# The last output chunk of a convolution network with a skewed LSTM, stored in two parts of columns

## The chip, the cores and the metric

The kernel runs on one Trainium2 chip, on 8 cores. Each core takes 2 of the 16 images and works alone; there is no exchange between cores. The metric is the device time in microseconds of the slowest core, as the median of several runs.

## What is computed

The input `x` is 16 images of 32 channels, 256 x 256, in float32. Four layers follow one another, each of the form `x = x + layer(group_norm(x))`: a 3x3 convolution with weights of +1 and -1, a spectral layer (a small corner of the 2D Fourier transform, mixed over channels), a depthwise 3x3 convolution whose taps are predicted from the pooled image, and a diagonal LSTM. Only the last one matters here:

```python
i2s = einsum('oc,bchy->bohy', W2, skewed) + b2
xs = moveaxis(i2s[:, :, :, :w], 3, 0)
def step(carry, xt):
    pc, ph = carry
    ph_shift = jnp.pad(ph, ((0, 0), (0, 0), (1, 0)))[:, :, :-1]
    g = xt + W1_prev @ ph_shift + W1_cur @ ph + b1
    o, f, i = sigmoid(g[:, 0:bo]), sigmoid(g[:, bo:2*bo]), sigmoid(g[:, 2*bo:3*bo])
    nc = f * pc + i * tanh(g[:, 3*bo:4*bo])
    nh = o * tanh(nc)
    return (nc, nh), nh
_, hs = lax.scan(step, (c0, c0), xs)
x = x + moveaxis(hs, 0, -1)
```

The scan has 256 steps, one for each column of the output, and each step needs the hidden state of the step before it.

## The kernel before

`program` (L1479) runs four phases on each core: `conv_phase`, `modes_phase`, `conv_phase` again, and `lstm_phase` (L1095). The change is in `lstm_phase` alone.

In `lstm_phase` the 128 partitions hold 2 images x 32 channels twice: `LOW`, partitions 0 to 63, for rows 0 to 127 of the image, and `HIGH`, partitions 64 to 127, for rows 128 to 255. The image lies in `img` for the whole phase, loaded in five parts by SP (L1220 to 1223). A step t computes column t of all rows that are live by then; from some step on the rows are cut into two chains (L1161) so that the engines can work on one chain while the other waits. In a step TensorE forms the gate sums (L1290), ScalarE evaluates two tanh over the gates (L1311), VectorE forms the new cell in three operations (L1387, L1390, L1393), ScalarE takes its tanh (L1323), VectorE writes the new hidden state into a ring of 8 columns (`hid`, L1403), and ScalarE copies it to the other half, shifted by one row (L1319).

The output is the hidden state plus the image. VectorE computes it in batches of `BATCH` = 4 columns (`output`, L1416), each cut into pieces (L1173) of at most 64 rows of one half. In the last steps a batch has four pieces: two of the low half, then two of the high half. The pieces of batch m are done one in each of the four steps after it (L1458, L1464); those of the last batch, number 63, follow one another after the last step (L1470). The last piece of a batch adds 1 to the semaphore `finished` (L1437). What a piece writes goes into `chunk`, which holds two buffers of `CW` = 32 columns for all 128 rows of both halves; eight chunks (`CHUNKS`) make the image, so chunk 7 holds columns 224 to 255, batches 56 to 63.

`store` (L1213) issues one DMA for each half of a chunk: 64 partitions, 128 rows in each, 32 columns of a row of `out`, which has 256 columns.

```python
to = out[:, :, HALF * half:HALF * (half + 1), CW * n:CW * (n + 1)]
eng.dma_start(to.rearrange("b c h w -> (b c) h w"), chunk[both[half], n % 2]).then_inc(stored[n % 2], 16)
```

SP stores both halves of chunks 0 to 6, each when `finished` has reached 8 times its number plus 8 (L1226) and, where rows of the chunk lie outside the live ones, when these are filled in (L1228). Of the last chunk SP stores the low half and ACT, whose instructions end with L1346 and L1347, the high half, both when `finished` is 64. Last, SP waits for both `stored` semaphores (L1231), 16 for each DMA.

Of the kernel before, what the change touches and what calls it, by code (L numbers as in the profile page):

```python
# [1075 lines left out]
STEPS = W  # L1076
# [3 lines left out]
BATCH = 4  # L1080
# [3 lines left out]
HALF = H // 2  # L1084
PARTS = (0, 9, 32, 64, 96, HALF)
WARM = 20
CW = 32
CHUNKS = STEPS // CW
# [6 lines left out]
def lstm_phase(nc, src, out, stats, wx, wxb, wh, bias):  # L1095
# [6 lines left out]
    with ExitStack() as ctx:  # L1102
        def sb(name, shape):
            return ctx.enter_context(nc.sbuf_tensor(f"{name}_ls", shape, F32))

        def sem(name):
            return ctx.enter_context(nc.semaphore(f"{name}_ls"))
# [5 lines left out]
        chunk = sb("chunk", [P, 2, HALF, CW])  # L1113
# [27 lines left out]
        edge_kept = sem("edge_kept")  # L1141
        finished = sem("finished")
        filled = sem("filled")
        stored = [sem(f"stored{b}") for b in range(2)]

        def rows(t):


            return min(H, T * (t // T + 1) + 1)
# [11 lines left out]
        def chains(t):  # L1161

            return [(0, 0, border(t)), (1, border(t), rows(t))][:1 if t < first_of[1] else 2]

        def done(k, t):

            return t + 1 - first_of[k]

        def grows(t):

            return t > first_of[1] and border(t) > border(t - 1)

        def pieces(m):  # L1173

            live = CW * (BATCH * m // CW + 1)
            return [(half, a, min(a + PIECE, live - HALF * half, HALF))
                    for half in range(2) for a in range(0, min(live - HALF * half, HALF), PIECE)]

        def late(n):

            live, r = CW * (n + 1), 16
            two = [(slice(0, P), a, a + r) for a in range(live, HALF, r)]
            return two + [(HIGH, a, a + r) for a in range(max(live - HALF, 0), min(live, HALF) if n < 4 else HALF, r)]
# [9 lines left out]
        def last_late(n):  # L1193
            return sum(len(late(k)) for k in range(n + 1))
# [14 lines left out]
        both = (LOW, HIGH)  # L1209
        cells = img[:, 0:HALF * WX].rearrange("p (r w) -> p r w", w=WX)  # L1210
        block = ctx.enter_context(nc.Block(name="lstm"))

        def store(eng, n, halves):  # L1213
            for half in halves:
                to = out[:, :, HALF * half:HALF * (half + 1), CW * n:CW * (n + 1)]
                eng.dma_start(to.rearrange("b c h w -> (b c) h w"), chunk[both[half], n % 2]).then_inc(stored[n % 2], 16)

        @block.sync
        def _(sp):
            for k, (a, b) in enumerate(zip(PARTS, PARTS[1:])):  # L1220
                for half in range(2):
                    sp.dma_start(cells[both[half], a:b, PAD:],
                                 src[:, :, HALF * half + a:HALF * half + b].rearrange("b c h w -> (b c) h w")).then_inc(img_loaded[k], 16)
            for n in range(CHUNKS):

                sp.wait_ge(finished, (n + 1) * CW // BATCH)  # L1226
                if late(n):
                    sp.wait_ge(filled, last_late(n))  # L1228
                store(sp, n, range(2) if n < CHUNKS - 1 else range(1))
            for b in range(2):  # L1230
                sp.wait_ge(stored[b], CHUNKS // 2 * 32)  # L1231

        @block.tensor
        def _(pe):
# [65 lines left out]
        @block.scalar  # L1300
        def _(act):

            act.wait_ge(link, 2)
            nc.scalar.activation(root[:], veps[:], ACT.Sqrt).then_inc(root_ready, 1)
            act.wait_ge(cleared, 1)
            nc.scalar.activation(cells[:, :, 0:PAD], ones[:], ACT.Copy, scale=st[:, 0:1]).then_inc(margin_ready, 1)

            def gates(c, t, r0, r1):
                for k in range(2):
                    act.wait_ge(sums_ready[k][c], done(c, t))  # L1310
                    nc.scalar.activation(gate[k][:, r0:r1], sums[:, c, t // BATCH % 2, k, 0:r1 - r0, t % BATCH], ACT.Tanh,  # L1311
                                         bias=bias[:, k:k + 1]).then_inc(gates_ready[k][c], 1)

            def shift(c, t, r0, r1):

                if c == len(chains(t)) - 1 and t + 1 < STEPS:
                    r1 = rows(t + 1)
                act.wait_ge(hid_ready[c], done(c, t) + (c == 0))
                nc.scalar.activation(hid[HIGH, t % RING, r0 + 1:r1 + 1], hid[LOW, t % RING, r0:r1], ACT.Copy).then_inc(shift_ready[c], 1)  # L1319

            def cell_tanh(c, t, r0, r1):
                act.wait_ge(cell_ready[c], done(c, t))
                nc.scalar.activation(tc[:, r0:r1], cell[:, r0:r1], ACT.Tanh, scale=0.5).then_inc(tanh_ready[c], 1)  # L1323

            for t in range(STEPS):
                now = chains(t)
                gates(*now[0][:1], t, *now[0][1:])
                if t > first_of[1] and not grows(t):
                    shift(1, t - 1, *chains(t - 1)[1][1:])
                cell_tanh(0, t, *now[0][1:])  # L1330
                if t % BATCH == 0 and 0 < t <= STEPS - CW:

                    c, t0 = len(chains(t - 1)) - 1, t - BATCH
                    act.wait_ge(hid_ready[c], done(c, t - 1) + (c == 0))
                    if c == 1:
                        act.wait_ge(shift_ready[c], done(c, t - 1))
                    for of, at in ((LOW, rows(t0) - 1), (HIGH, rows(t0))):
                        ins = nc.scalar.copy(edge[of, t0:t], hid[of, t0 % RING:t0 % RING + BATCH, at])  # L1338
                    ins.then_inc(edge_kept, 1)
                if len(now) == 2:  # L1340
                    gates(1, t, *now[1][1:])
                    shift(0, t, *now[0][1:])
                    cell_tanh(1, t, *now[1][1:])
                    if t + 1 == STEPS or grows(t + 1):
                        shift(1, t, *now[1][1:])
            act.wait_ge(finished, STEPS // BATCH)  # L1346
            store(act, CHUNKS - 1, range(1, 2))  # L1347

        @block.vector
        def _(dve):  # L1350
# [7 lines left out]
            for q in range(2 * NB):  # L1358
                ins = v.tensor_copy(st[C * q:C * (q + 1)], stats[C * q:C * (q + 1), q % NB])
# [10 lines left out]
            for half in range(2):  # L1370
                for g in range(NB):
                    here = slice(both[half].start + C * g, both[half].start + C * (g + 1))
                    for k, pair in enumerate(GATES):
                        for a, q in enumerate(pair):
                            ins = v.tensor_scalar(wx[half][here, k, a, g], wxb[here, q], scl[here, 0:1], None, ALU.mult)
# [40 lines left out]
            def output(m, i):  # L1416

                t0, (half, r0, r1) = BATCH * m, pieces(m)[i]
                buf, at, n = t0 // CW % 2, t0 % CW, rows(t0)
                live = min(max(n - HALF * half, r0), r1)  # L1420
                off = HALF * half + half
                h = hid[both[half], t0 % RING:t0 % RING + BATCH].rearrange("p t r -> p r t")
                if i == 0:
                    c = len(chains(t0 + BATCH - 1)) - 1
                    dve.wait_ge(hid_ready[c], done(c, t0 + BATCH - 1) + (c == 0))
                    if at == 0 and t0 >= 2 * CW:
                        dve.wait_ge(stored[buf], 32 * (t0 // CW // 2))
                while PARTS[parts_in.n] < r1:
                    dve.wait_ge(img_loaded[parts_in.n], 32)
                    parts_in.next()  # L1430
                for a, b in ((r0, live), (live, r1)):
                    if a == b:
                        continue
                    of = h[:, a + off:b + off] if b == live else h[:, n - 1 + half:n + half].broadcast_to([NB * C, b - a, BATCH])
                    ins = v.scalar_tensor_tensor(out=chunk[both[half], buf, a:b, at:at + BATCH], in0=of, scalar=0.5,  # L1435
                                                 in1=cells[both[half], a:b, PAD + t0:PAD + t0 + BATCH], op0=ALU.mult, op1=ALU.add)
                if i == len(pieces(m)) - 1:  # L1437
                    ins.then_inc(finished, 1)

            def late_output(n, piece):  # L1440

                of, a, b = piece
                lanes, t0 = of.stop - of.start, CW * n
                dve.wait_ge(edge_kept, (n + 1) * CW // BATCH)
                while parts_in.n < len(PARTS) - 1:
                    dve.wait_ge(img_loaded[parts_in.n], 32)
                    parts_in.next()
                h = edge[of, t0:t0 + CW].rearrange("p (a t) -> p a t", a=1).broadcast_to([lanes, b - a, CW])
                v.scalar_tensor_tensor(out=chunk[of, n % 2, a:b], in0=h, scalar=0.5, in1=cells[of, a:b, PAD + t0:PAD + t0 + CW],  # L1449
                                       op0=ALU.mult, op1=ALU.add).then_inc(filled, 1)  # L1450

            parts_in = Count(0)
            for t in range(STEPS):
                m, tau = t // BATCH, t % BATCH
# [120 lines left out]
```

## Time and profile before

| | us |
|---|---|
| median of 3 runs | 1381.69 |
| lowest and highest run | 1380.05, 1386.1 |
| profiled execution | 1382.3 |
| span of its slowest core, number 6 | 1380.5 |
| spans of its cores | 1369.2 to 1380.5 |

| engine | busy us | share of the span |
|---|---|---|
| TensorE (PE) | 1036.6 | 75% |
| VectorE (DVE) | 831.6 | 60% |
| ScalarE (ACT) | 669.0 | 48% |
| GpSimd (POOL) | 55.6 | 4% |

The span runs from the first to the last instruction of a core. Times within the trace are microseconds from the start of the span of the core that is named, core 6 where none is. Busy shares are means over four phases with different limits, so they say little about the end of the program, which is what the change touches. The DMA share in a table of windows is the mean over the core's 16 DMA engines of the time that packets took in them; it can be over 1, as packets of one engine overlap. SPq and ACTq are the instructions of the sequencers that issue DMAs: their time is that of the issue and not of the transfer.

### The profile page before, as it was taken

The numbers are of one execution on the slowest core, as the hardware profiler recorded it, in microseconds if no ns is written. First come the engines' busy times: TensorE is split into PE (matmuls) and PEld (weight loads), VectorE is DVE, ScalarE is ACT, GpSimd is POOL, SyncE is SP. The second block draws the span as 40 slices with busy tenths as digits, with TensorE's granted clock in tenths as the row PEclk, the third lists the DMA queues.
The fourth block names the chain that finished last, engine by engine and source line by source line (L and its number), as shares of the span: only waits on it lengthen the run. The fifth ranks groups of instructions, "written<-read, shape, count | busy, mean of one in ns | idle before, by whom it ended". The sixth has DMA issues, their size and how long they took to land.

```text
span 1380.5 us, 19179 instructions; the slowest of 8 cores (1369.2 to 1380.5 us)
## 1 busy us (share of the span) xinstructions
PE 1036.6 (75%) x6664; PEld 708.7 (51%) x6664; DVE 831.6 (60%) x2649; ACT 669.0 (48%) x1917; POOL 55.6 (4%) x49
## 2 busy tenths in 40 slices
PE   0499997689599899986766766668887776776772
PEld 0133332367334343345666656667777666666661
DVE  4467333756535453343456565766777777887883
ACT  0144342637085534422333333346776776776773
POOL 0000000044400000000000000000000000000000
PEclk9999999789699999989999999999999999999995
DMA  9597784994792133449930450050500502203106
GB/s 194 110 247 192 192 265 100 257 225 89 140 202 62 46 95 92 98 111 197 198 53 14 48 54 8 1 61 1 62 1 1 62 1 36 27 1 43 20 1 61
DMA packets 240592, 126.58 MB, mean 92 GB/s; under 512 B 139600, under 2 KB 239376, under 8 KB 240464
## 3 DMA queue, kind: packets, MB, share of 16 engines
q1 hardware_dynamic: 228864, 119.00, 44.2%
q0 software_dynamic: 1408, 4.49, 1.3%
q10 hardware_dynamic: 10224, 1.86, 1.0%
q8 instruction: 54, 0.88, 0.3%
q14 instruction: 42, 0.34, 0.1%
HBM read 70.50 MB, written 50.33 MB: 88 GB/s over the span
## 4 chain that ended last, share of the span: by engine, by line
DVE 26%; ACT 13%; PE 10%; issue 4%; DMA 2%; SPq 0%; DVEq 0%
PE sums_ls L1290 8%; ACT gate_ls L1311 7%; DVE ig_ls L1390 6%; DVE cell_ls L1393 6%; DVE hid_ls L1403 6%; DVE fc_ls L1387 5%; ACT tc_ls L1323 4%; DVE chunk_ls L1435 3%; DMA img_ls<-x 2%; PE sums_ls L1275 1%; ACT hid_ls L1319 1%; PE sums_ls L1265 1%; DVE chunk_ls L1449 1%; ACT edge_ls L1338 1%; DVE cell_ls L1413 0%
## 5 line engine op out<-in xcount | busy, mean ns | idle before, releaser
L1290 PE MATMUL sums_ls<-hid_ls,wh 128*128 128x128 f32 (+3 forms) x1568 | 275.3, 299 | 201.5 <-ACT hid_ls L1319 106.9
L1290 PEld LDWEIGHTS sums_ls<-hid_ls,wh 128*128 128x128 f32 x1568 | 211.5, 196 | 258.7 <-DVE hid_ls L1403 140.3
L300 PE MATMUL cps_l<-xb_l,wf_l 128*64 128x512 f32 x744 | 335.3, 605 | 0.0
L1311 ACT ACTIVATE gate_ls<-sums_ls,bias 128x128 f32<-128x128 f32 (+27 forms) x784 | 223.1, 331 | 143.6 <-PE sums_ls L1290 137.0
L1265 PE MATMUL sums_ls<-img_ls,wx 128*128 128x128 f32 (+10 forms) x1344 | 210.8, 274 | 5.2 <-DMA img_ls<-x 5.2
L425 ACT ACTIVATE oc_l<-cps_l,nb_l 128x512 f32<-128x512 f32 x128 | 87.9, 687 | 238.0 <-PE cps_l L300 222.9
L1323 ACT ACTIVATE tc_ls<-cell_ls 64x77 f32<-64x77 f32 (+27 forms) x392 | 108.5, 277 | 169.3 <-DVE cell_ls L1393 169.3
L1265 PEld LDWEIGHTS sums_ls<-img_ls,wx 128*128 128x128 f32 x1344 | 186.7, 195 | 5.5 <-DMA img_ls<-x 4.6
L298 PE MATMUL cps_l<-xa,wf_l 128*64 128x512 f32 x384 | 179.6, 616 | 8.4 <-issue 8.4
L1403 DVE SCALAR_TENSOR_TENSOR hid_ls<-gate_ls,tc_ls 64x93 f32<-64x93 f32 (+27 forms) x512 | 120.6, 235 | 90.6 <-ACT tc_ls L1323 87.2
L586 DVE BATCH_NORM_STATS2 ost_l<-oc_l 128x6 f32<-128x512 f32 x128 | 82.1, 683 | 144.9 <-ACT oc_l L425 144.7
L298 PE MATMUL cps_l<-xa_l,wf_l 128*64 128x512 f32 x384 | 166.1, 593 | 0.0
L1387 DVE SCALAR_TENSOR_TENSOR fc_ls<-gate_ls,cell_ls 64x77 f32<-64x77 f32 (+27 forms) x392 | 94.7, 242 | 100.9 <-ACT gate_ls L1311 92.0
L1275 PE MATMUL sums_ls<-wh 128*128 128x128 f32 x936 | 141.6, 282 | 0.0
L1275 PEld LDWEIGHTS sums_ls<-wh 128*128 128x128 f32 x936 | 122.0, 194 | 0.0
L298 PEld LDWEIGHTS cps_l<-xa_l,wf_l 128*64 128x64 f32 x384 | 51.7, 136 | 106.4 <-issue 99.2
L298 PEld LDWEIGHTS cps_l<-xa,wf_l 128*64 128x64 f32 x384 | 50.6, 140 | 105.3 <-issue 98.5
L1393 DVE SCALAR_TENSOR_TENSOR cell_ls<-fc_ls,ig_ls 64x77 f32<-64x77 f32 (+27 forms) x392 | 95.1, 243 | 13.5
L1390 DVE SCALAR_TENSOR_TENSOR ig_ls<-gate_ls 64x77 f32<-64x77 f32 (+27 forms) x392 | 96.5, 246 | 8.8 <-ACT gate_ls L1311 1.6
L300 PEld LDWEIGHTS cps_l<-xb_l,wf_l 128*64 128x64 f32 x744 | 99.2, 138 | 0.1
L1435 DVE SCALAR_TENSOR_TENSOR chunk_ls<-hid_ls,img_ls 64x256 f32<-64x256 f32 (+10 forms) x208 | 90.9, 456 | 8.4 <-DMA img_ls<-x 5.3
L1319 ACT ACTIVATE hid_ls<-hid_ls 64x128 f32<-64x128 f32 (+15 forms) x272 | 76.8, 283 | 12.0 <-DVE cell_ls L1413 2.1
(173 smaller groups left out, 831.4 us busy)
## 6 DMA issues: line engine op xcount, KB each, us to landing
x<-oc_l SPq DMA_DIRECT2D x252, 128.0 KB, 2.4
out_dram<-chunk_ls SPq DMA_DIRECT2D x15, 1024.0 KB, 14.1
img_ls<-x SPq DMA_DIRECT2D x6, 2048.0 KB, 32.1
xa<-in_x_dram SPq DMA_DIRECT2D x32, 256.0 KB, 11.1
xa_l<-in_x_dram SPq DMA_DIRECT2D x32, 256.0 KB, 7.9
xa<-x SPq DMA_DIRECT2D x8, 1024.0 KB, 7.9
xh_md<-x SPq DMA_DIRECT2D x8, 1024.0 KB, 15.9
xa<-x SPq DMA_DIRECT2D x32, 256.0 KB, 8.1
```

The costliest lines, as they stand in the source:

```text
L298: ins = nc.tensor.matmul(cps[0:2 * C, b], wf[u][:, dw], xa[u][:, k:k + GK, dw:dw + W], **f)
L300: ins = nc.tensor.matmul(cps[2 * C:P, b], wf[u][:, dw], copy_b[:, :, dw:dw + W], **f)
L1265: nc.tensor.matmul(sums[:, c, m % 2, k, a - r0:b - r0], tile(wx[half], k), x, start=a == r0, stop=False, skip_group_check=True)
L1275: nc.tensor.matmul(to, tile(wh, 0), tile(wh, 1), start=alone, stop=alone, skip_group_check=True)
L1290: nc.tensor.matmul(sums[:, c, m % 2, k, 0:width(c, t), tau], tile(wh, k), hid[:, (t - 1) % RING, r0:r0 + width(c, t)], start=False, stop=T ...
L1311: nc.scalar.activation(gate[k][:, r0:r1], sums[:, c, t // BATCH % 2, k, 0:r1 - r0, t % BATCH], ACT.Tanh, bias=bias[:, k:k + 1]).then_inc(g ...
L1323: nc.scalar.activation(tc[:, r0:r1], cell[:, r0:r1], ACT.Tanh, scale=0.5).then_inc(tanh_ready[c], 1)
L1387: v.scalar_tensor_tensor(out=fc[:, now], in0=gate[0][LOW, now], scalar=1.0, in1=cell[:, now], op0=ALU.add, op1=ALU.mult)
L1390: v.scalar_tensor_tensor(out=ig[:, now], in0=gate[0][HIGH, now], scalar=1.0, in1=gate[1][HIGH, now], op0=ALU.add, op1=ALU.mult).then_inc(p ...
L1393: v.scalar_tensor_tensor(out=cell[:, now], in0=fc[:, now], scalar=0.5, in1=ig[:, now], op0=ALU.mult, op1=ALU.add).then_inc(cell_ready[c], 1)
L1403: ins = v.scalar_tensor_tensor(out=h[of, r0 + shift:r1 + shift], in0=gate[1][LOW, now], scalar=1.0, in1=tc[:, now], op0=ALU.add, op1=ALU.mult)
L1435: ins = v.scalar_tensor_tensor(out=chunk[both[half], buf, a:b, at:at + BATCH], in0=of, scalar=0.5, in1=cells[both[half], a:b, PAD + t0:PAD ...
```

## The change

The last chunk is stored in two parts. Columns 0 to 27 of it, batches 56 to 62, are stored by SP, both halves, once `finished` is 63. Columns 28 to 31, batch 63, are stored by SP for the low half, once the second piece of the last batch has added 1 to a new semaphore `low_finished`, and by ACT for the high half, once `finished` is 64. `store` gets the first and the last column as arguments. The loop over chunks ends one sooner, and the final wait for the second `stored` semaphore counts two DMAs more.

```diff
+        low_finished = sem("low_finished")
...
-        def store(eng, n, halves):
+        def store(eng, n, halves, a=0, b=CW):
             for half in halves:
-                to = out[:, :, HALF * half:HALF * (half + 1), CW * n:CW * (n + 1)]
-                eng.dma_start(to.rearrange("b c h w -> (b c) h w"), chunk[both[half], n % 2]).then_inc(stored[n % 2], 16)
+                to = out[:, :, HALF * half:HALF * (half + 1), CW * n + a:CW * n + b]
+                eng.dma_start(to.rearrange("b c h w -> (b c) h w"), chunk[both[half], n % 2, :, a:b]).then_inc(stored[n % 2], 16)
...
-            for n in range(CHUNKS):
+            for n in range(CHUNKS - 1):
 
                 sp.wait_ge(finished, (n + 1) * CW // BATCH)
                 if late(n):
                     sp.wait_ge(filled, last_late(n))
-                store(sp, n, range(2) if n < CHUNKS - 1 else range(1))
+                store(sp, n, range(2))
+            sp.wait_ge(finished, STEPS // BATCH - 1)
+            store(sp, CHUNKS - 1, range(2), 0, CW - BATCH)
+            sp.wait_ge(low_finished, 1)
+            store(sp, CHUNKS - 1, range(1), CW - BATCH, CW)
             for b in range(2):
-                sp.wait_ge(stored[b], CHUNKS // 2 * 32)
+                sp.wait_ge(stored[b], CHUNKS // 2 * 32 + 32 * b)
...
             act.wait_ge(finished, STEPS // BATCH)
-            store(act, CHUNKS - 1, range(1, 2))
+            store(act, CHUNKS - 1, range(1, 2), CW - BATCH, CW)
...
                 if i == len(pieces(m)) - 1:
                     ins.then_inc(finished, 1)
+                elif m == STEPS // BATCH - 1 and pieces(m)[i + 1][0] > half:
+                    ins.then_inc(low_finished, 1)
```

## Rows read from the trace of the kernel before

**Rows 1.** The page: its head, and the chain that ended last by engine.

```profile
span 1380.5 us, 19179 instructions; the slowest of 8 cores (1369.2 to 1380.5 us)
...
DVE 26%; ACT 13%; PE 10%; issue 4%; DMA 2%; SPq 0%; DVEq 0%
```

**Rows 2.** Timeline of the end: start, us, engine, line, out<-in, idle before.

```profile
1356.53 1.19 PE L1290 MATMUL sums_ls<-hid_ls,wh 128*128 128x128 f32 x4 [0.88 <-ACT hid_ls L1319]
...
1358.60 1.19 PE L1290 MATMUL sums_ls<-hid_ls,wh 128*128 128x128 f32 x4 [0.88 <-ACT hid_ls L1319]
1358.79 0.60 DVE L1435 SCALAR_TENSOR_TENSOR chunk_ls<-hid_ls,img_ls 64x256 f32<-64x256 f32 x1
...
1361.53 0.31 ACT L1319 ACTIVATE hid_ls<-hid_ls 64x128 f32<-64x128 f32 x1 [0.35 <-DVE hid_ls L1403]
1361.92 2.19 DVE L1435 SCALAR_TENSOR_TENSOR chunk_ls<-hid_ls,img_ls 64x256 f32<-64x256 f32 x4 [0.43 <-ACT hid_ls L1319]
1364.14 0.60 SPq L1216 DMA_DIRECT2D out_dram<-chunk_ls  x1
1364.15 0.71 ACTq L1216 DMA_DIRECT2D out_dram<-chunk_ls  x1
```

**Rows 3.** Windows of the tail (last columns: PEclk, DMA share, GB/s), and SP's wait.

```profile
1365.25:1365.50 0.25, 0.00 (x0) 0.00 (x0) 0.00 (x0) 0.00 (x0) 0.00 (x0) 0.50 0.04 8
...
1366.00:1368.00 2.00, 0.00 (x0) 0.00 (x0) 0.00 (x0) 0.00 (x0) 0.00 (x0) 0.50 1.43 146
1368.00:1370.00 2.00, 0.00 (x0) 0.00 (x0) 0.00 (x0) 0.00 (x0) 0.00 (x0) 0.50 1.67 132
...
1376.00:1377.00 1.00, 0.00 (x0) 0.00 (x0) 0.00 (x0) 0.00 (x0) 0.00 (x0) 0.50 1.65 174
1377.00:1378.00 1.00, 0.00 (x0) 0.00 (x0) 0.00 (x0) 0.00 (x0) 0.00 (x0) 0.50 1.63 173
...
1379.00:1379.30 0.30, 0.00 (x0) 0.00 (x0) 0.00 (x0) 0.00 (x0) 0.00 (x0) 0.50 0.09 9
...
SPq L1231 <- DMA out_dram<-chunk_ls: 15.3, 1, 15.3
```

**Rows 4.** SP's issues in the timeline and by line, and the page's DMA packets.

```profile
755.48 7.67 SPq L1216 DMA_DIRECT2D out_dram<-chunk_ls  x2
1069.07 6.56 SPq L1216 DMA_DIRECT2D out_dram<-chunk_ls  x2
1267.07 6.63 SPq L1216 DMA_DIRECT2D out_dram<-chunk_ls  x2
...
L1216 SPq DMA_DIRECT2D out_dram<-chunk_ls x15: 595/653/6969, 755.5 to 1364.1; - x15
...
DMA packets 240592, 126.58 MB, mean 92 GB/s; under 512 B 139600, under 2 KB 239376, under 8 KB 240464
```

**Rows 5.** Windows of the pair of stores issued at 1267.07.

```profile
1268.00:1268.40 0.40, 0.40 (x4) 0.40 (x5) 0.13 (x1) 0.24 (x1) 0.00 (x0) 1.00 0.11 19
1268.40:1268.80 0.40, 0.40 (x6) 0.40 (x5) 0.26 (x1) 0.38 (x3) 0.00 (x0) 1.00 1.23 202
1268.80:1269.20 0.40, 0.33 (x3) 0.12 (x2) 0.32 (x2) 0.38 (x3) 0.00 (x0) 1.00 1.21 204
...
1281.00:1281.40 0.40, 0.40 (x5) 0.40 (x5) 0.04 (x2) 0.33 (x2) 0.00 (x0) 1.00 0.31 31
```

**Rows 6.** Timeline of DVE's output pieces, beside that pair and after it.

```profile
1269.70 0.60 DVE L1435 SCALAR_TENSOR_TENSOR chunk_ls<-hid_ls,img_ls 64x256 f32<-64x256 f32 x1
...
1279.30 0.66 DVE L1435 SCALAR_TENSOR_TENSOR chunk_ls<-hid_ls,img_ls 64x164 f32<-64x164 f32 x2
1282.55 0.59 DVE L1435 SCALAR_TENSOR_TENSOR chunk_ls<-hid_ls,img_ls 64x256 f32<-64x256 f32 x1
...
1288.93 0.60 DVE L1435 SCALAR_TENSOR_TENSOR chunk_ls<-hid_ls,img_ls 64x256 f32<-64x256 f32 x1
```

**Rows 7.** A window with loads of 1 KB rows (plain image and constants).

```profile
256.00:257.00 1.00, 0.92 (x9) 0.68 (x7) 0.48 (x1) 0.90 (x2) 0.00 (x0) 1.00 1.10 375
```

**Rows 8.** Cores 3 and 4: spans, and the last issue of SP in each timeline.

```profile
core 3: 1377.5 us, clock 0.944
core 4: 1369.2 us, clock 0.957
...
1359.47 0.60 SPq L1216 DMA_DIRECT2D out_dram<-chunk_ls  x1
...
1354.29 0.60 SPq L1216 DMA_DIRECT2D out_dram<-chunk_ls  x1
```

## The prediction

> **What bounds the kernel now.** I read the page's head and its chain first [rows 1]: the chain that ended last runs through DVE, ACT and PE for nearly all its length, and only the end of the program is touched by the change, so the end is the stage to read. The timeline of that end [rows 2] gives the order on core 6, the slowest: the piece of batch 62 that completes the count 63 of `finished` ends at 1359.39 (1358.79 + 0.60), the last step's shift at 1361.84, the four pieces of batch 63 run from 1361.92 to 1364.11, and at 1364.14 SP and ACT each issue one half of the last chunk. After that no engine computes. The windows of the tail [rows 3] show bytes from 1365.5 to 1379.0, and the span ends at 1380.5. So the tail is 16.4 us: 1.35 from issue to first byte, 13.5 of transfer, 1.5 from the last byte to the end. SP's wait on `stored` is this same stretch, 15.3 us [rows 3]. The tail of the step loop itself is a chain of dependent steps; the change leaves it alone.
>
> What the transfer is made of decides the case. A chunk is 64 partitions x 128 rows x 2 halves = 16,384 pieces of 32 columns, 128 B each, because a row of `out` is 1 KB long and a chunk takes 128 B of it. The page's packet counts agree: 139,600 packets under 512 B, and eight chunks of 16,384 are 131,072 of them [rows 4]. With 16 DMA engines, that is 1,024 descriptors on each. 13.5 us / 1,024 = 13.2 ns for one; at the tail's steady 173 GB/s it is 128 B / (173/16 GB/s) = 11.8 ns, with 1.63 to 1.65 of a packet in flight on an engine [rows 3].
>
> **Part 1: the early store (columns 0 to 27).** SP no longer waits for count 64 but for 63, so it issues at 1359.42 instead of 1364.14: 4.7 us earlier. It issues both halves; before, SP had only one and ACT the other. Seven earlier pairs went out on SP; the six that stand alone in the timeline hold it for 6.6 (1069.07) to 7.7 us (755.48), a second issue alone for up to 6.97 [rows 4]. So SP is held until about 1366.1 to 1367.1. The bytes of such a pair, the one issued at 1267.07, run from 1268.4 to 1281.2, 12.8 us on one queue [rows 5], with the first byte 1.3 us after the issue; so one queue moves a chunk as quickly as two. For 112 B instead of 128 B I take the same 12.8 us, as the number of descriptors is the same. First bytes: 1359.42 + 1.35 = 1360.75. Does the transfer disturb the end of the steps, which now runs beside it? The pair of 1267 ran beside steps: a piece of output comes with each step, and from the one at 1269.70 to that at 1279.30 three steps took 9.60 us with the transfer; from 1282.55 to 1288.93 two took 6.38 without it, 3.20 and 3.19 us a step [rows 6]. I cost that at 0. If the last steps, 2.07 us apart (1356.53 to 1358.60 [rows 2]), were stretched by as much as 0.1 us each, the one and a half that are left would cost under 0.2.
>
> **Part 2: the added wait and the third issue on SP.** `low_finished` is complete at 1361.92 + about 1.1 = 1363.0. SP is still held by its second issue then, so the wait ends before it begins and costs 0; behind it on SP stand only the third issue and the two waits for `stored`. If SP were free at 1360.7 instead, it would wait until 1363.0 and the third issue would still stand ahead of ACT's. ACT waits for count 64 as before, and issues its half at 1364.14 as before, 0.7 us. The increment on one more DVE instruction and the larger count on `stored` cost nothing that a row could show: the DVE instructions and their number stay.
>
> **Part 3: twice the descriptors.** Columns 28 to 31 are 16 B of each row. The third issue and ACT's are 8,192 descriptors of 16 B each, 1,024 more on every DMA engine. The engines do not go idle before these arrive: at 1365.5, when ACT's could start, the early pair has had 4.75 of its 12.8 us. So the work is one sum per engine: 1,024 x 112 B, then (or interleaved) 1,024 x 16 B, and only the price of a 16 B descriptor is open. No row shows a store of 16 B. From below: by bytes it would be 1/8 of 13.2 = 1.65 ns. A straight line is nearer: 1 KB rows move at 375 GB/s at best [rows 7], 43.7 ns each, against 11.8 for 128 B, so 35.6 ps per byte, which leaves 7.8 ns for 16 B (and 11.2 for 112 B, 0.6 us less on the pair). From above, within this reasoning: all of the 13.2 ns that a 128 B descriptor of the last store took. The line comes from loads of a kilobyte, the other end from stores of the same rows to the same tensor, and it is the latter that are nearest; I take 10 ns, between them: 10.2 us.
>
> The Trainium skill (DMA: Bandwidth & Descriptors, "Why small descriptors are slow (HBM only)") gives each packet about 3 cycles on top of one per 32 B. By it 112 B cost as much as 128 B, and 16 B cost 4 cycles against 7, an estimate of 6.8 ns beside the 11.8 of the row; the sum below would be 3.3 us lower by it. No row here shows which is right.
>
> **Sum.** 1360.75 + 12.8 (pair) + 0.7 (the last store took 13.5 where the pair of 1267 took 12.8) + 10.2 = 1384.45 for the last byte, + 1.5 = 1385.95 against 1380.5: **+5.5 us**. What is hidden (4.7 us of transfer beside the last steps) is less than what the second set of descriptors costs. With the line's ends: 1360.75 + 12.2 + 8.0 + 1.5 = 1382.45, +2.0. With equal price at the last store's pace: 1360.75 + 13.5 + 13.5 + 1.5 = 1389.25, +8.8. The profiled execution took 1382.3, 1.8 more than its span, and lies 0.6 over the median of the three runs, 1381.69; I add the difference to the median: 1387.2. The break-even price of a 16 B descriptor, where the change is worth nothing, is (10.2 - 5.5) / 1,024 = 4.6 ns.
>
> **Rival A: bytes count, not descriptors.** Then the whole transfer is as long as before, 13.5 us, and merely starts 4.7 us earlier: 1381.69 - 4.7 = 1377.0, not slower than before. For it: the rate starts at 202 to 204 GB/s and drops to 173 with the same size of packet [rows 3, 5], so something other than a fixed price per descriptor has a say. If that first rate held, 10.1 ns, the gain would be 13.5 - 10.3 + 4.7 = 7.9 us, the lowest end. Against it: 128 B at 173 and 1 KB at 375 GB/s; were bytes all that counts, these would be alike. It decides where 16 B cost less than 4.6 ns. Chance 0.10.
>
> **Rival B: a 16 B write costs more than a 128 B one.** Before, each descriptor wrote a whole 128 B piece that begins at a multiple of 128; now two descriptors of two queues write parts of it, 112 and 16 B. If the memory must read and merge for such a part, 16 B could take longer. No row shows a partial write. For it: the pace of the same 128 B store falls to 132 to 146 GB/s in the first 5 us of the tail without any work on this core's engines [rows 3], and the tails of the cores differ, 14.9 us on core 4 (1354.29 to 1369.2) and 18.0 on core 3 (1359.47 to 1377.5) [rows 8]; so the receiving side sets the pace at times. Against it: 128 B stores show no such penalty beside the steady rate. At twice 13.2 ns: 1360.75 + 13.5 + 27.0 + 1.5 = 1402.75, +22.3: 1404.0; it decides from 13.2 ns up. Chance 0.28. The Trainium skill (DMA: Bandwidth & Descriptors, "Specifications") says that below 512 B the engine does read-modify-write; that holds for 128 B too, so this rule alone does not tell how much worse 16 B are.
>
> **How the numbers follow.** Forecast (a 16 B descriptor costs 7.8 to 13.2 ns, +2.0 to +8.8): 0.62. A: 0.10. B: 0.28. A difference of 0.5% (6.9 us) is about what a measurement of this kernel can tell from no change. In the forecast's case that is passed from 11.4 ns up, a third of its span: 0.18 after weighting to the middle; with all of B that is 0.46 slower. Faster by over 0.5% is only the lowest end of A, 0.02; the rest, 0.52, is the same. The range leaves out the lower part of A (some 0.07) and the upper part of B (some 0.12): 1379 to 1399; the forecast's own is 1383.7 to 1390.5.
>
> **What would show it.** Right: an SP issue of two at about 1359.4 on core 6's clock, holding SP some 7 us, a third at about 1367, ACT's at 1364.1; step times unchanged; 16,384 more packets under 512 B; DMA busy without a gap from 1360.8 until about 1384, with GB/s falling far below 130 in the last 8 to 10 us while the share of the DMA engines stays up; tail from last DVE instruction to the end about 22 us instead of 16.4. Wrong: the last byte before 1379 (A), a low rate lasting past 1388 (B), a pause on the queues between the early pair and the 16 B pieces, or steps after 1360 longer than 2.1 us.

## The result and the profile after

The changed kernel took 1550.24 us (median of 4 runs, 1549.56 to 1554.33) against 1382.66 for the kernel before in the runs beside it: a ratio of 1.1197, with a 95% interval of 1.117 to 1.1224. I had predicted 1387.2, in a range of 1379 to 1399. In some executions of each of these kernels, the one before too, the cores of one die show a lower granted clock and the time is some per cent longer; such times are listed where they occur, but ratios and readings use the others.

The head of the page and its packet counts, for the kernel after:

```profile
span 1549.0 us, 19181 instructions; the slowest of 8 cores (1532.3 to 1549.0 us)
...
DMA packets 257008, 126.58 MB, mean 82 GB/s; under 512 B 156016, under 2 KB 255792, under 8 KB 256880
```

The packets are as forecast: 156,016 - 139,600 [rows 4] = 16,416 more under 512 B, which are the 16,384 and 32 others, and the same 126.58 MB. The end of the timeline of core 1, now the slowest (start, us, engine, line, out<-in):

```profile
1355.16 1.19 PE L1295 MATMUL sums_ls<-hid_ls,wh 128*128 128x128 f32 x4 [0.88 <-ACT hid_ls L1324]
...
1357.24 1.19 PE L1295 MATMUL sums_ls<-hid_ls,wh 128*128 128x128 f32 x4 [0.88 <-ACT hid_ls L1324]
1357.43 0.60 DVE L1440 SCALAR_TENSOR_TENSOR chunk_ls<-hid_ls,img_ls 64x256 f32<-64x256 f32 x1
1358.06 51.04 SPq L1217 DMA_DIRECT2D out_dram<-chunk_ls  x2
...
1360.56 2.21 DVE L1440 SCALAR_TENSOR_TENSOR chunk_ls<-hid_ls,img_ls 64x256 f32<-64x256 f32 x4 [0.43 <-ACT hid_ls L1324]
1362.81 0.71 ACTq L1217 DMA_DIRECT2D out_dram<-chunk_ls  x1
```

Set beside [rows 2], the steps are unchanged: 2.08 us apart, and the last four pieces take 2.21 us where they took 2.19. SP issues its early pair as soon as batch 62 is done (1357.43 + 0.60), 4.75 us before ACT's issue. But the pair holds SP for 51.04 us, where the earlier pairs held it for 6.6 to 7.7 [rows 4]. ACT's issue comes at 1362.81, 1.3 us sooner than on core 6 before, and from there to the end of the span it is 186.2 us instead of 16.4. The difference, 169.8 - 1.3 = 168.5 us, is all that the span has gained (1549.0 - 1380.5). What lies ahead of ACT's issue took as long as before, but for these 1.3 us.

The windows of that tail, on the same core (last three columns: PEclk, DMA share, GB/s), answer to [rows 3]:

```profile
1359.00:1360.00 1.00, 0.00 (x0) 0.00 (x0) 0.59 (x3) 0.48 (x2) 0.00 (x0) 0.50 0.77 113
1360.00:1361.00 1.00, 0.00 (x0) 0.00 (x0) 0.57 (x2) 0.31 (x1) 0.00 (x0) 0.50 1.83 31
1361.00:1362.00 1.00, 0.00 (x0) 0.00 (x0) 0.97 (x3) 0.00 (x0) 0.00 (x0) 0.50 1.12 14
1370.00:1375.00 5.00, 0.00 (x0) 0.00 (x0) 0.00 (x0) 0.00 (x0) 0.00 (x0) 0.50 1.98 8
...
1500.00:1520.00 20.00, 0.00 (x0) 0.00 (x0) 0.00 (x0) 0.00 (x0) 0.00 (x0) 0.50 1.49 17
1520.00:1530.00 10.00, 0.00 (x0) 0.00 (x0) 0.00 (x0) 0.00 (x0) 0.00 (x0) 0.50 1.94 4
1540.00:1549.00 9.00, 0.00 (x0) 0.00 (x0) 0.00 (x0) 0.00 (x0) 0.00 (x0) 0.50 0.22 1
```

Two things are to be seen. The DMA engines are never idle (a share of 1.5 to 2.0 nearly to the end), yet they move 4 to 31 GB/s where they moved 132 to 174. And the fall begins within the second microsecond, at 1360, before ACT's issue at 1362.81 and while SP is still held in its second issue: there is no piece of 16 B yet. So it is not the new small pieces alone that are slow; the pieces of 112 B are, too. The issues by line say the same from SP's side:

```profile
L1217 SPq DMA_DIRECT2D out_dram<-chunk_ls x17: 595/5900/103116, 754.2 to 1409.1; - x17
...
DMA to landing us min/median/max: 8.9/15.3/163.3
```

The third issue of SP, one half in 16 B pieces, starts at 1409.1, when the second at last lets go, and itself holds SP for 103.1 us. The median landing, from a store's issue to its end, is 15.3 us, where the kernel before had 14.3; the loss lies in the four DMAs of the last chunk.

### The profile page after: what moved, and what is told of

Its sections match the earlier page's. It is cut to its first block, busy times and chain, and to the rows that moved or that the text cites. A ratio compares the mean times of both kernels' runs of the same rounds, so it can differ in the third digit from the quotient of the medians.

```text
span 1549.0 us, 19181 instructions; the slowest of 8 cores (1532.3 to 1549.0 us)
## 1 busy us (share of the span) xinstructions
PE 1035.7 (67%) x6664; PEld 707.7 (46%) x6664; DVE 831.3 (54%) x2649; ACT 669.7 (43%) x1917; POOL 54.7 (4%) x49
## 2 busy tenths in 40 slices
DMA packets 257008, 126.58 MB, mean 82 GB/s; under 512 B 156016, under 2 KB 255792, under 8 KB 256880
## 4 chain that ended last, share of the span: by engine, by line
DVE 23%; ACT 12%; PE 9%; issue 4%; DMA 2%; SPq 0%; DVEq 0%
PE sums_ls L1295 7%; ACT gate_ls L1316 6%; DVE ig_ls L1395 5%; DVE hid_ls L1408 5%; DVE cell_ls L1398 5%; DVE fc_ls L1392 4%; ACT tc_ls L1328 4%; DVE chunk_ls L1440 2%; DMA img_ls<-x 2%; ACT hid_ls L1324 1%; PE sums_ls L1280 1%; PE sums_ls L1270 1%; DVE chunk_ls L1456 1%; ACT edge_ls L1343 1%; DVE cell_ls L1418 0%
## 5 line engine op out<-in xcount | busy, mean ns | idle before, releaser
L1398 DVE SCALAR_TENSOR_TENSOR cell_ls<-fc_ls,ig_ls 64x77 f32<-64x77 f32 (+27 forms) x392 | 95.1, 243 | 13.5
## 6 DMA issues: line engine op xcount, KB each, us to landing
out_dram<-chunk_ls SPq DMA_DIRECT2D x14, 1024.0 KB, 12.8
```

The costliest lines, as they stand in the source:

```text
L1398: v.scalar_tensor_tensor(out=cell[:, now], in0=fc[:, now], scalar=0.5, in1=ig[:, now], op0=ALU.mult, op1=ALU.add).then_inc(cell_ready[c], 1)
```

## The experiments

Four theories stood after the trace, of why a piece, the part of one row that one descriptor moves, is slow. T1: it covers only a part of what the memory writes at once. T2: only small pieces are slow, and hold up the others. T3: the two parts of one 128 B stretch collide. T4: the source is no longer one run in a partition of `chunk`. A piece that begins or ends inside what T1 calls a whole is called cut below. In the runs with a profile alone, the beginning of the tail differs by up to 14 us between executions, so I read them by the tail: from the first issue of the last chunk's store that is named to the end of the span.

**Only the early store, and only the late one.** Each leaves the other out, with its columns of `out`; the counts that SP waits for at the end go down to match. Edits against the changed kernel:

```diff
-            sp.wait_ge(low_finished, 1)
-            store(sp, CHUNKS - 1, range(1), CW - BATCH, CW)
+            sp.wait_ge(finished, STEPS // BATCH)
...
-            act.wait_ge(finished, STEPS // BATCH)
-            store(act, CHUNKS - 1, range(1, 2), CW - BATCH, CW)
...
```

```diff
-            sp.wait_ge(finished, STEPS // BATCH - 1)
-            store(sp, CHUNKS - 1, range(2), 0, CW - BATCH)
...
```

Expected of the early one alone: 

> Leaves out columns 28 to 31 of the last chunk: only the early store of 112 B pieces is made, and no 16 B ones. T1 (partial pieces: a piece of 112 B at the start of a 128 B stretch of out is slow by itself, as the last 16 B of it are only a part of what the memory writes at once): the 16,384 pieces keep a mean of 100 ns or more each per DMA engine, the time stays above 1460 us. T2 (size: only the 16 B pieces are slow and hold up the 112 B ones that share the engines with them): the pair of 112 B takes about 13 us from 1360, and the end is set by the last step: about 1376 to 1380 us. T3 (collision: 112 B and 16 B pieces of one 128 B stretch, on two queues at once, get in each other's way): as T2, 1376 to 1380 us. T4 (the source: pieces of 112 B out of 128 B are no longer one run in a partition of chunk): as T1, above 1460 us.

Expected of the late one alone: 

> Leaves out columns 0 to 27 of the last chunk: only the 16 B pieces of columns 28 to 31 are stored. T1 (partial pieces): 16 B are a part as well, the 16,384 pieces cost about as much as the 112 B ones, some 90 ns or more each on a DMA engine: above 1450 us. T2 (size): also slow, above 1450 us, and here with the whole loss of the change, about 1545 us. T3 (collision): fast, 8 to 13 ns each, 1377 to 1383 us. T4 (the source): as T1, above 1450 us. My prediction's reasoning (a 16 B piece costs 7.8 to 13.2 ns): 1377 to 1382 us.

Measured in the profiled executions: 1474.11 us with the early store alone, 1444.15 with the late one alone (a second run of each took 1533.04 and 1490.77). Timeline and a window of the early one (core 0), then, for the late one (core 6), the timeline and a window:

```profile
1358.17 52.71 SPq L1216 DMA_DIRECT2D out_dram<-chunk_ls  x2
```

```profile
1390.00:1400.00 10.00, 0.00 (x0) 0.00 (x0) 0.00 (x0) 0.00 (x0) 0.00 (x0) 0.50 1.96 11
```

```profile
1362.51 0.60 SPq L1217 DMA_DIRECT2D out_dram<-chunk_ls  x1
1363.64 0.71 ACTq L1217 DMA_DIRECT2D out_dram<-chunk_ls  x1
```

```profile
1390.00:1400.00 10.00, 0.00 (x0) 0.00 (x0) 0.00 (x0) 0.00 (x0) 0.00 (x0) 0.50 1.99 3
```

The DMA engines are full (shares of 1.96 and 1.99) and move 11 and 3 GB/s. The spans were 1472.3 and 1442.3, so the 112 B pieces alone take 114.1 us from SP's issue, and the 16 B pieces alone 78.7 us from ACT's. Together that is 192.8 us; both in one kernel took 190.9 (1358.06 to 1549.0). The costs add, so a collision is not what makes the loss: T3 falls. Core by core the two tails add up to within 4 us of what both took on five cores, and fall 15 to 22 us short of it on three. The 112 B pieces are slow with no small ones beside them, and the late ones do not carry the whole loss: T2 falls. T1 had asked for 90 ns a piece and over 1450 us of the late store, and got a little less. With 1.35 us ahead of the first byte and 1.5 after the last, as before, one piece cost a DMA engine, on average, (114.1 - 2.85) / 1,024 = 109 ns and (78.7 - 2.85) / 1,024 = 74 ns, against 13.2. The price of 74 ns is that of one core in one execution; the eight cores of that run had tails of 46.6 to 78.7 us. It is also a mean of unlike pieces: in this core's trace half of the 16 B packets took 9 ns or less, and 26% took over 40 ns and hold 94% of the packets' time.

**The kernel before, its last chunk written 16 B aside.** Number, size, source and queues are those of the kernel before; only the place in `out` differs: the chunk lands in columns 220 to 251, and columns 252 to 255 are left out.

```diff
         def store(eng, n, halves):
+            d = 4 if n == CHUNKS - 1 else 0
+            if d:
+                eng.wait_ge(stored[0], CHUNKS // 2 * 32)
             for half in halves:
-                to = out[:, :, HALF * half:HALF * (half + 1), CW * n:CW * (n + 1)]
+                to = out[:, :, HALF * half:HALF * (half + 1), CW * n - d:CW * (n + 1) - d]
```

Expected: 

> The kernel before, but the last chunk is written 4 columns (16 B) to the left of its place, with one more wait of SP and ACT for the stores of chunk 6, which is long over; the output is wrong there. Number, size and source of the pieces are those of the kernel before; only the place in out is not a multiple of 128 B. T1 (partial pieces): each piece now begins and ends inside a stretch that the memory writes at once, so it is slow: above 1450 us. T2, T3 and T4: no change, 1378 to 1386 us.

Measured: 1533.59 us. The timeline of core 3, whose span was 1531.8, and one window:

```profile
1372.10 0.59 SPq L1219 DMA_DIRECT2D out_dram<-chunk_ls  x1
1372.11 0.72 ACTq L1219 DMA_DIRECT2D out_dram<-chunk_ls  x1
```

```profile
1440.00:1460.00 20.00, 0.00 (x0) 0.00 (x0) 0.00 (x0) 0.00 (x0) 0.00 (x0) 0.50 1.90 12
```

12 GB/s in the middle, and a tail of 159.7 us for 128 B pieces, from nothing but their place. Their source is the one of the kernel before, so T4 cannot be the whole cause, and only T1 had forecast this. A piece now has a cut at both ends, and costs (159.7 - 2.85) / 1,024 = 153 ns, more than the 109 or the 74 ns of the two kinds with one cut end, less than both together. Over the cores the tails are 127.4 to 159.7 us.

**The cut moved to column 16, then to 24.** Pieces of 64 + 64 B, and of 96 + 32 B.

```diff
+SPLIT_AT = 16
...
-            sp.wait_ge(finished, STEPS // BATCH - 1)
-            store(sp, CHUNKS - 1, range(2), 0, CW - BATCH)
+            sp.wait_ge(finished, STEPS // BATCH - (CW - SPLIT_AT) // BATCH)
+            store(sp, CHUNKS - 1, range(2), 0, SPLIT_AT)
             sp.wait_ge(low_finished, 1)
-            store(sp, CHUNKS - 1, range(1), CW - BATCH, CW)
+            store(sp, CHUNKS - 1, range(1), SPLIT_AT, CW)
...
-            store(act, CHUNKS - 1, range(1, 2), CW - BATCH, CW)
+            store(act, CHUNKS - 1, range(1, 2), SPLIT_AT, CW)
```

Expected with 16: 

> The change with its cut moved from column 28 to column 16: columns 0 to 15 are stored when batch 59 is done, columns 16 to 31 at the end, both as pieces of 64 B at multiples of 64 B. T1 (partial pieces), if 64 B at a multiple of 64 B is a whole one: the early half is over before the end, and the last 16,384 pieces take 9 to 12 ns each: 1377 to 1382 us, at or a little below the kernel before. T2 (size): 64 B lie between 16 and 128; if the price grew as pieces get smaller, above 1400 us. T3 (collision): the early store is over some 10 us before the late one begins, so no collision: 1377 to 1382 us. T4 (the source): pieces of 64 B out of 128 B are no run either: above 1450 us.

Expected with 24 (the same edit with `SPLIT_AT = 24`): 

> The change with its cut at column 24: pieces of 96 B stored when batch 61 is done, pieces of 32 B at the end; both begin and end at multiples of 32 B, but not of 64 B. G64 (a piece is slow where an end of it is no multiple of 64 B): as slow as the change, 1500 to 1560 us, since each piece has one such end, as the 112 B and 16 B pieces had. G32 (the same with 32 B): 1374 to 1384 us; with 10 ns for a 32 B piece instead of 12 it would be some 2 us below the kernel before.

Measured: 1383.98 us against 1384.45, ratio 0.9987 (0.9956 to 1.0018), with the cut at 16; 1386.7 against 1387.37, ratio 0.9998 (0.9986 to 1.001), at 24. Windows of the late parts, first with 64 B pieces (core 2), then with 32 B pieces (core 7), and the timeline of the latter from its last issue, whose span was 1384.5:

```profile
1375.00:1380.00 5.00, 0.00 (x0) 0.00 (x0) 0.00 (x0) 0.00 (x0) 0.00 (x0) 0.50 1.39 85
1380.00:1385.00 5.00, 0.00 (x0) 0.00 (x0) 0.00 (x0) 0.00 (x0) 0.00 (x0) 0.50 1.88 81
```

```profile
1375.00:1380.00 5.00, 0.00 (x0) 0.00 (x0) 0.00 (x0) 0.00 (x0) 0.00 (x0) 0.50 1.84 40
```

```profile
1369.70 0.71 ACTq L1218 DMA_DIRECT2D out_dram<-chunk_ls  x1
```

The loss of 168 us is gone, though each piece's source is again a part of a run in `chunk`, for which T4 had over 1450 us: T4 falls. 81 GB/s in 64 B pieces is 64 B / (81/16 GB/s) = 12.6 ns a piece on an engine; 40 GB/s in 32 B pieces is 12.8 ns; 128 B pieces took 11.8 [rows 3]. A piece that is not cut has nearly one price, from 32 to 128 B. This is also why these versions, which do hide the early part entirely, gain next to nothing: the late part has 16,384 pieces like the whole chunk, and its tail is 14.8 us (1369.70 to 1384.5) where that of the whole chunk was 16.4. Over the cores it is 13.7 to 15.4 us at column 24, and was 14.9 to 18.0 [rows 8]: some 1.6 us less in the mean, which lies within the interval of either ratio. Both times are 2 to 3 us above the ranges expected of T1 and G32, which the kernel before beside them exceeds as well.

**Written 32 B aside.** The shift of before with `d = 8`: the chunk lands in columns 216 to 247, and columns 248 to 255 are left out.

Expected: 

> The kernel before, with the last chunk written 8 columns (32 B) to the left of its place, so the output is wrong there; pieces of 128 B that begin and end at a multiple of 32 B, not of 64 B. G64: two cut ends for each piece, about 1530 us as with the shift by 4 columns. G32: no change, 1378 to 1390 us.

Measured: 1392.06 us in one run, 2 us above G32's range (the kernel before beside it: median 1387.37, 1384.27 to 1423.02). The timeline of core 6, whose span was 1390.3, and a window:

```profile
1375.56 0.60 SPq L1219 DMA_DIRECT2D out_dram<-chunk_ls  x1
1375.56 0.72 ACTq L1219 DMA_DIRECT2D out_dram<-chunk_ls  x1
```

```profile
1380.00:1385.00 5.00, 0.00 (x0) 0.00 (x0) 0.00 (x0) 0.00 (x0) 0.00 (x0) 0.50 1.65 174
```

The tail is 14.7 us and the rate 174 GB/s, as in the kernel before; the run is longer than its neighbours because its tail began late. With the cut at 24 this puts the unit at 32 B: an end at a multiple of 32 B is free, one 16 B beside it is not. G64 falls in both.

**Reading cut pieces.** The kernel before, with a load of 16,384 pieces of 112 B ahead of its last store, into the free buffer; nothing uses them.

```diff
...
+                if n == CHUNKS - 1:
+                    continue
...
+            sp.wait_ge(stored[0], CHUNKS // 2 * 32)
+            for half in range(2):
+                part = src[:, :, HALF * half:HALF * (half + 1), CW * (CHUNKS - 1):STEPS - BATCH]
+                sp.dma_start(chunk[both[half], 0, :, 0:CW - BATCH], part.rearrange("b c h w -> (b c) h w")).then_inc(read, 16)
+            sp.wait_ge(finished, STEPS // BATCH)
+            store(sp, CHUNKS - 1, range(1))
+            sp.wait_ge(read, 32)
```

Expected: 

> The kernel before with an added load on SP ahead of its last store: once batch 62 is done, columns 224 to 251 of the phase's input are read into the buffer of chunk that is free by then, 16,384 pieces of 112 B that nothing uses; SP waits for them at the end. R (reads of cut pieces cost as little as whole ones, 12 to 13 ns): 5 us of them run beside the last steps, the rest, some 8 us, delays the last store: about 1388 to 1393 us. S (cut pieces are as slow to read as to write, 100 ns): about 1480 us.

Measured: 1412.56 us in the profiled execution (three runs, the others 1427.21 and 1428.94). Timeline of its core 1, whose span was 1410.8, and three windows:

```profile
1371.70 12.79 SPq L1236 DMA_DIRECT2D chunk_ls<-x  x2
...
1376.43 0.71 ACTq L1217 DMA_DIRECT2D out_dram<-chunk_ls  x1
...
1384.54 17.55 SPq L1217 DMA_DIRECT2D out_dram<-chunk_ls  x1
```

```profile
1376.00:1378.00 2.00, 0.00 (x0) 0.00 (x0) 0.40 (x1) 0.00 (x0) 0.00 (x0) 0.50 0.16 23
1378.00:1380.00 2.00, 0.00 (x0) 0.00 (x0) 0.00 (x0) 0.00 (x0) 0.00 (x0) 0.50 0.26 36
1380.00:1382.00 2.00, 0.00 (x0) 0.00 (x0) 0.00 (x0) 0.00 (x0) 0.00 (x0) 0.50 1.13 157
```

The tail from ACT's issue is 34.4 us, 18 more than in the kernel before; with the 4.7 us that the load had ahead of it, 22.7 us for 1,024 pieces an engine, 22 ns each if all of it went to the reads. S, at 100 ns, falls. R's time is missed as well, by 20 us, but not by the price of a read. Where nearly all of the traffic is the load, at 1380 to 1382, a packet is in an engine for 1.13 x 112 B / (157/16 GB/s) = 12.9 ns. Before that, with all reads issued or being issued, the engines are nearly idle, at shares of 0.16 and 0.26; and the load's two issues hold SP for 12.79 us, so that SP's half of the last store is issued at 1384.54, 8.1 us after ACT's. Why the load came to the engines so slowly is not settled.

**What limits the cut pieces.** Only the late store, its two DMAs of 64 partitions split into DMAs of 8, 4 and 16 partitions (with fewer than 16, fewer DMA engines take part, as the shares below show), or both issued by SP. Columns 0 to 27 of the last chunk are left out in all four. The edit with 8 against the late store alone:

```diff
-                to = out[:, :, HALF * half:HALF * (half + 1), CW * n + a:CW * n + b]
-                eng.dma_start(to.rearrange("b c h w -> (b c) h w"), chunk[both[half], n % 2, :, a:b]).then_inc(stored[n % 2], 16)
+                to = out[:, :, HALF * half:HALF * (half + 1), CW * n + a:CW * n + b].rearrange("b c h w -> (b c) h w")
+                lanes = 8 if n == CHUNKS - 1 else NB * C
+                for p in range(0, NB * C, lanes):
+                    eng.dma_start(to[p:p + lanes], chunk[both[half].start + p:both[half].start + p + lanes, n % 2, :, a:b]).then_inc(stored[n % 2], 16)
```

Expected with 8 partitions: 

> Leaves out columns 0 to 27 of the last chunk and stores columns 28 to 31 in 16 DMAs of 8 partitions instead of 2 of 64 (8 from SP, 8 from ACT), so that fewer DMA engines carry the same 16,384 pieces of 16 B. M (the memory takes only so many cut pieces in a time, whoever sends them): the same end as with all engines, 1440 to 1450 us. E (each DMA engine waits for its own cut pieces): with half the engines twice the 78 us, about 1520 us. If the trace shows all 16 engines at work, the run says nothing.

Expected with 4: 

> As the run with 8 partitions to a DMA (columns 0 to 27 of the last chunk left out), but 32 DMAs of 4 partitions, so a quarter of the DMA engines. With all engines the 16,384 cut pieces took 79 us, with half of them 50. C (the price of a cut piece grows with the number of pieces in flight on the core, and falls as they get fewer): 50 us or less again, the profiled tail ends within 50 us of the first issue, time 1400 to 1420 us. E (an engine can't do better than it did with eight: 50 us x 8/16 engines' share per piece, so 24 ns a piece and engine at least): four engines need about 100 us, 1460 us.

Expected with 16: 

> As the runs with 8 and 4 partitions to a DMA (columns 0 to 27 of the last chunk left out), but 8 DMAs of 16 partitions, so the partitions go out in the same order in groups, on all the DMA engines. D (the number of DMA engines with cut pieces in flight sets the price): about 79 us of tail from ACT's first issue, as with all engines and 64 partitions. O (the order, few partitions at a time, sets it): about 50 us, as with 8 and 4.

Expected with 64 partitions, both halves on SP's queue: 

> Leaves out columns 0 to 27 of the last chunk, as the run with the late pieces alone, but SP issues both halves, one behind the other, so one queue on all 16 engines. C (pieces in flight): with one queue instead of two fewer pieces are under way at a time, 45 to 60 us of tail instead of 79: 1405 to 1425 us. N (it was the number of engines or the order of the partitions that helped with 8 partitions to a DMA, not the number of queues): 75 to 85 us as before, about 1440 us.

Measured: 1418.13, 1421.33, 1427.11 and 1458.22 us. Windows in the middle of the tails with 8 (core 1), 4 (core 2) and 16 partitions (core 6):

```profile
1385.00:1390.00 5.00, 0.00 (x0) 0.00 (x0) 0.00 (x0) 0.00 (x0) 0.00 (x0) 0.50 0.96 5
```

```profile
1385.00:1390.00 5.00, 0.00 (x0) 0.00 (x0) 0.00 (x0) 0.00 (x0) 0.00 (x0) 0.50 0.46 5
```

```profile
1390.00:1400.00 10.00, 0.00 (x0) 0.00 (x0) 0.00 (x0) 0.00 (x0) 0.00 (x0) 0.50 1.95 4
```

The DMA share is 0.96, 0.46 and 1.95: half, a quarter and all of the engines, two packets in flight on each, at the same 4 to 5 GB/s. The tails from ACT's first issue are 48.8 us (1367.49 to 1416.3), 49.6 (1369.90 to 1419.5) and 56.5 (1368.84 to 1425.3) on these cores, and 40.9 to 49.9, 49.6 to 52.0 and 55.0 to 59.3 over all eight. With one queue of 64 partitions it is 80.4 from SP's issue (1376.00 to 1456.4), as with two.

So neither M nor E was right as written. E falls most plainly: on four engines a cut piece costs an engine (49.6 - 2.85) / 4,096 = 11.4 ns, no more than a whole one, so the 74 ns with sixteen are not an engine's own work on a piece. With sixteen engines, 16,384 / 75.85 = 216 cut pieces per us leave a core, with four 16,384 / 46.8 = 350, where whole ones go at 16,384 / 13.5 = 1,214. I take the wait to lie behind the engines; no run shows where, nor one rate for it, and with four the 11.4 ns may be the engines' own limit.

C, the number of pieces in flight, got its time with four engines, but not with one queue, and with 16 partitions the share is 1.95, as good as the 1.99 with 64, and the tail some 20 us shorter: C falls. That run comes nearer to O than to D, so on these cores it is mostly the order, few partitions at a time, that makes the difference to 79 us, less the number of engines and not the number of queues. These are single executions, and two cores of the late store alone had tails of 46.6 and 56.1 us with no split at all; how far the order alone explains it is not settled. In all runs all eight cores store at about the same time; what one core alone would pay is not shown.

The same split in the kernel before, with whole pieces of 128 B in DMAs of 8 partitions:

Expected: 

> The kernel before with the last chunk's whole 128 B pieces stored in 16 DMAs of 8 partitions, so with half the DMA engines; nothing is left out. If whole pieces are limited by the engines (11.8 ns a piece on each, however many engines there are), half of them need twice the 13.5 us, some 24 to 27 us: about 1393 to 1400 us. If whole pieces too are limited behind the engines, as the cut ones seem to be: no change, 1380 to 1388 us.

Measured: 1409.12 us; a tail of 32.6 us (1374.70 to 1407.3, core 2), twice that of the kernel before:

```profile
1374.70 27.90 ACTq L1218 DMA_DIRECT2D out_dram<-chunk_ls  x8
```

```profile
1385.00:1390.00 5.00, 0.00 (x0) 0.00 (x0) 0.00 (x0) 0.00 (x0) 0.00 (x0) 0.50 0.44 71
```

71 GB/s on eight engines is 128 B / (71/8 GB/s) = 14.4 ns a piece, with 0.88 of a packet in flight on each: whole pieces are limited by the number of engines. The time was some 10 us over what I had expected, of which the late start of this tail is the larger part.

## Why the prediction was wrong

**What bounds the end.** Right: the tail is set by descriptors, 16,384 to a set and 1,024 on each engine, and the rest of the program took as long as before.

**Part 1, the early store.** Its start was right (4.75 us ahead of ACT's issue; 4.7 predicted), and that it leaves the steps alone. The first step that failed is "for 112 B instead of 128 B I take the same 12.8 us, as the number of descriptors is the same". The pair alone took 114.1 us from its issue to the end, some 111 of them for the transfer. I had costed the smaller part of each row with care and taken the larger part for a whole one, although 112 B end 16 B short of a multiple of 32 just as the other part begins there.

**Part 2, the added wait.** It cost nothing by itself, as argued, but the third issue came at 1409.1 and not at about 1367, since the second held SP for so long.

**Part 3, the price of a 16 B descriptor.** The second step that failed is "From above, within this reasoning: all of the 13.2 ns that a 128 B descriptor of the last store took". A 16 B descriptor measured 74 ns on average, and the term of 10.2 us some 76. My upper end rested on stores of the same rows to the same tensor as the nearest, and these differ in the one thing that counts: they cover whole units. The idea of a flat price for each descriptor was sound for whole pieces, 11.8, 12.6 and 12.8 ns for 128, 64 and 32 B, and on four engines even for the cut ones, 11.4 ns. So between 32 and 128 B neither Rival A, by which bytes count, nor the line through 375 GB/s is borne out.

**What small pieces cost.** Whole pieces of 32 B cost an engine 12.8 ns against 11.8 for 128 B. The Trainium skill ("DMA: Bandwidth & Descriptors", "Why small descriptors are slow (HBM only)") gives a packet some 3 cycles on top of its beats of 32 B, an estimate of 4 cycles against 7; the measurement decides. Whole units of 32 B keep one price from 32 to 128 B, and only pieces of 112, 16 and shifted 128 B cost many times as much. By the Trainium skill ("DMA: Bandwidth & Descriptors", "Specifications") the engine reads, modifies and writes below 512 B; all the pieces here are below that, so the size of 512 B is not where this loss begins.

**Rival B**, held at 0.28, was the nearest: a write of a part costs more. It had the unit and the size wrong. It took 128 B for the whole, but parts of 64, 96 and 32 B cost no more than 128 B, so the unit is 32 B. And I put it at +22.3 us, twice the price of a whole piece, for the 16 B pieces alone. Measured was +168: 109 ns for the 112 B pieces and 74 for the 16 B ones, 8 and 6 times the price. No row of before held a cut piece, so "twice" was a guess, and the range ended below even that. That the memory reads and merges the rest of the unit is still only argued; what the runs show is where the cost appears (writes with an end off a multiple of 32 B), that it is not an engine's own work on a piece, and that reads of the same pieces do not bear it.

**The gain that was sought** is not there even with whole pieces: at columns 16 and 24 the early part is hidden and the time is the same, because the late part has as many pieces and each has the same price.

## What to carry to other kernels

Where a store is divided, let every piece begin and end at a multiple of 32 B in device memory; a cut through such a unit cost 6 to 8 times the price of a whole piece here, on both sides of it. Count pieces and not bytes: pieces of 32 to 128 B cost a DMA engine 12 to 13 ns each, so a store shortened in its rows takes nearly as long as before. That fewer pieces would shorten the tail follows from this, but no run here tried it. And where no row of a profile shows the kind of access that a change brings in, a range built from the nearest rows has no upper end; say so and measure that access by itself first.

## What the runs showed that I had not expected

Cut pieces went faster with fewer of the DMA engines: tails of 40.9 to 49.9 us over the cores with eight and 49.6 to 52.0 with four, against 46.6 to 78.7 with all sixteen and 64 partitions at a time, while whole pieces take twice as long with eight (32.6 us). Sixteen engines with 16 partitions at a time lie between, at 55.0 to 59.3. And issuing an early store is not free for its sequencer: SP was held for 51 us by the pair of 112 B stores and for 103 us by the single one of 16 B, and this one, queued behind the pair, began only at 1409.1.
